# Attention blocks turned a quarter of a step later, and the small work of three engines re-placed

## The chip, the cores and the metric

The kernel runs on one core of a Trainium2 chip. The metric is the device time in microseconds (us) of one execution. The engines are TensorE (PE, its weight loads shown apart as PEld), VectorE (DVE), ScalarE (ACT), GpSimd (POOL) and SyncE (SP, which issues DMAs); they run at the same time and each runs its own instructions in the order in which they are written.

## The reference

One layer stack on a sequence of 1024 tokens of width 256. The change touches only the attention, which runs three times:

```python
x = x + L0_attn_a(_layernorm(x))        # a scan (state space) layer
x = x + L0_ffn(_layernorm(x))           # attention (32 q, 8 kv heads of 64) and 16 experts, top 4
x = x + L0_attn_b(_layernorm(x))        # attention alone
x = x + L0_ffn(_layernorm(x))
# each attention, causal, for each kv head k and its 4 query heads:
q, k, v = rope(h @ wq), rope(h @ wk), h @ wv
p = softmax(mask(q @ k.T / 8))
out += concat(p @ v) @ wo
```

## The kernel before

One call of `attention` is 64 steps: one kv head (a group of 4 query heads) and one tile of 128 query rows each. A tile t sees (t+1) x 128 keys, so a step is called w1 to w8 here by its width. From the first full group on, the order of steps repeats every eight: w5, w6, w1, w7, w2, w8, w3, w4 (`_TURN` holds the tiles, counted from 0). A loop in hardware runs 16 steps a turn; it turns between a w6 and a w1 step. All matrix work is in 32-bit floats split in a high and a low part.

A step n is written as four quarters s = 0..3, one for each query head. In quarter s, TensorE makes the scores of head s (`scores`, two bank pairs in turn, so head s waits until ScalarE has read head s-2), VectorE takes the row maximum (`maximum`), and ScalarE the exponentials (`prob`, L505). In between stand the later stages of earlier steps:

- Blocks. The probabilities of 128 keys and all 4 heads are one block, so a step of width w leaves w blocks. TensorE turns a block (`turn`, 4 transposes, two banks `pt` in turn), ScalarE copies its high part (`pT_hi`), VectorE subtracts to get the low part (`pT_lo`), and only then is the bank free for the block after next. TensorE then meets the block with V (`values`, two matmuls that add up in the bank `o_ps`). `QUARTERS` says how many blocks of a tile belong to each of four parts. Before, step n turns the blocks of step n-1, part s in quarter s. V meets the last part of step n-2 in quarter 0, parts 0 and 1 of n-1 in quarter 2, and part 2 in quarter 3.
- The bank `shared`. Four users take it in turn within each step: `turn_qk` (the transposes of q and k of step n+1) with its two readers, ScalarE (`qT`, `kT` high parts) and VectorE (`split_qk`, the low parts); `project` (q, k, v of step n+3) with ScalarE's `qkv_raw`; and `output` (the product with wo for step n-4, and the turned reciprocals for step n-3) with VectorE's `oT` (called norm here) and its addition to the residual (called add). Each user waits for the readers of the user before.
- Small work. ScalarE takes `o_ps` out to `o_all` (from where SyncE moves it by four DMAs and GpSimd packs it), and copies the high part of `oT` (L471), of which GpSimd makes the low part for `output`.

Of the kernel before, what the change touches and what calls it, by code (L numbers as in the profile page):

```python
# [106 lines left out]
def normalise(c, src, layer, rms_eps, w_cols, hT, dst, splits=None, meanwhile=None):  # L107
# [7 lines left out]
    with ExitStack() as ctx:  # L115
# [18 lines left out]
        with nc.Block() as block:  # L134
# [105 lines left out]
QUARTERS = {1: (0, 1, 0, 0), 2: (0, 1, 1, 0), 3: (1, 1, 1, 0), 4: (1, 1, 1, 1),  # L240
            5: (1, 2, 1, 1), 6: (1, 2, 1, 2), 7: (2, 2, 1, 2), 8: (2, 2, 2, 2)}


def attention(c, h_parts, w, acc):
# [25 lines left out]
    with ExitStack() as ctx:  # L270
# [23 lines left out]
        def real(n, it):  # L294
            return it is not None or 0 <= n < STEPS
# [18 lines left out]
        def turning(n, s):  # L314

            return n - 1, s

        def used(n, s):

            return ((n - 2, (3,)), (n - 1, ()), (n - 1, (0, 1)), (n - 1, (2,)))[s]  # L320
# [21 lines left out]
        with nc.Block() as block:  # L342
            @block.tensor
            def _(pe):
# [71 lines left out]
                def turn(m, part, it):  # L416
                    for b, j in blocks(m, part):
                        if j == 0:
                            pe.wait_ge(exp_done, at(exp_done, m, G, it))
                        if it is not None or b >= 2:  # L420
                            pe.wait_ge(lo_done, at_block(lo_done, b - 2, it))
                        for h in range(G):
                            ins = pe.transpose(pt[b % 2][:, h * P:(h + 1) * P],  # L423
                                               prob[m % 2][:, h, j * P:(j + 1) * P], c.ident[:, :])
                        ins.then_inc(t_done, 1)

                def values(m, part, it):
                    V, last = vv[group(m) % 2], tile(m)
                    for b, j in blocks(m, part):
# [11 lines left out]
                def step(n, it):  # L441
                    for s in range(4):
                        if real(n, it):
                            scores(n, s, it)
                        if s == 0 and real(n + 1, it):
                            turn_qk(n, it)
                        if s == 2 and real(n + 3, it):
                            project(n, it)
                        if s == 3 and (real(n - 4, it) or real(n - 3, it)):
                            output(n, it)  # L450
                        m, part = turning(n, s)
                        if real(m, it):
                            turn(m, part, it)
                        m, parts = used(n, s)
                        if real(m, it):
                            for part in parts:
                                values(m, part, it)
# [3 lines left out]
            def _(a):  # L461
# [3 lines left out]

                def step(n, it):
                    for s in range(4):
                        if s == 0 and real(n - 4, it):
                            m = n - 4
                            a.wait_ge(norm_done, at(norm_done, m, 1, it))  # L470
                            a.activation(oT_parts[0][:, :], oT[:, :], ACT.Copy).then_inc(ohi_done, 1)  # L471
                        if s == 2 and real(n + 3, it):
                            m = n + 3
                            a.wait_ge(proj_done, at(proj_done, m, 1, it))
                            if real(m - 2, it):
                                a.wait_ge(rope_done, at(rope_done, m - 2, 1, it))
                            a.activation(raw[m % 2][:, :], shared[:, 0:GW], ACT.Copy).then_inc(raw_done, 1)  # L477
                        m, part = turning(n, s)
                        if real(m, it):
                            for b, j in blocks(m, part):  # L480
                                a.wait_ge(t_done, at_block(t_done, b, it))
                                if it is not None or b >= RING:
                                    a.wait_ge(pv_done, at_block(pv_done, b - RING, it))
                                a.activation(pT_hi[:, b % RING, :], pt[b % 2], ACT.Copy).then_inc(hi_done, 1)  # L484
                        if s == 0 and real(n + 1, it):
                            m = n + 1
                            t = tile(m)
                            a.wait_ge(tq_done, at(tq_done, m, 1, it))
                            for x in range(2):
                                half = slice(x * HD, (x + 1) * HD)  # L490
                                a.activation(qT[m % 2][half, :, x, :],
                                             shared[half, 0:2 * P].rearrange("p (j n) -> p j n", j=PAIRS), ACT.Copy,
                                             scale=float(HD) ** -0.5)
                            a.activation(kT[group(m) % 2][:, 0, t * P:(t + 1) * P], shared[:, 2 * P:3 * P],  # L494
                                         ACT.Copy).then_inc(qhi_done, 1)
                        if s == 1 and real(n - 2, it):
                            m = n - 2
                            a.wait_ge(pv_done, at_block(pv_done, last_block(m), it))
                            if real(m - 1, it):
                                a.wait_ge(crossed, at(crossed, m - 1, 64, it))  # L500
                            a.activation(o_all[:, :, :, :].rearrange("p j x n -> p (j x n)"), o_ps, ACT.Copy).then_inc(o_evac, 1)
                        if real(n, it):
                            width = (tile(n) + 1) * P
                            a.wait_ge(max_done, at(max_done, n, s + 1, it))
                            a.activation(prob[n % 2][:, s, 0:width], s_of(s)[:, 0:width], ACT.Exp,  # L505
                                         bias=nmax[:, s:s + 1], scale=1.0,
                                         accum_out=sums[:, n % 2, s:s + 1]).then_inc(exp_done, 1)
                        if s == 3:
                            for part, t, freed in ((0, 1, proj_done), (1, 6, op_done)):
                                g = split_group(n, t, it)  # L510
                                if g is not None:
                                    if g >= 2 or it is not None:
                                        a.wait_ge(freed, at(freed, 8 * g - 7, 1, it))
                                    a.wait_ge(w.loaded[part], w.at(w.loaded[part], g, 16, it))
                                    a.activation(w.parts[part][g % 2][0][:, :, :], w.raw[part][:, :, :],
                                                 ACT.Copy).then_inc(w.hi_done[part], 1)
# [3 lines left out]
            def _(v):  # L520
# [17 lines left out]

                def step(n, it):
                    for s in range(4):  # L540
                        if real(n, it):
                            maximum(n, s, it)
                        if s == 3 and real(n - 3, it):
                            m = n - 3
                            v.wait_ge(rc_done, at(rc_done, m, 1, it))
                            v.wait_ge(pack_done, at(pack_done, m, 1, it))
                            if real(m - 1, it):
                                v.wait_ge(olo_done, at(olo_done, m - 1, 1, it))
                            v.tensor_tensor(oT[:, :], rec_ps, packed[m % 2][:, :, :].rearrange("p j n -> p (j n)"),
                                            ALU.mult).then_inc(norm_done, 1)  # L550
                        if s == 3 and real(n - 4, it):
                            m = n - 4
                            v.wait_ge(op_done, at(op_done, m, 1, it))
                            v.tensor_tensor(acc[:, tile(m), :], acc[:, tile(m), :], op_ps, ALU.add).then_inc(add_done, 1)
                        m, part = turning(n, s)
                        if real(m, it):
                            for b, j in blocks(m, part):
                                v.wait_ge(hi_done, at_block(hi_done, b, it))
                                v.tensor_tensor(pT_lo[:, b % RING, :], pt[b % 2], pT_hi[:, b % RING, :].bitcast(F32),  # L559
                                                ALU.subtract).then_inc(lo_done, 1)  # L560
                        if s == 0 and real(n + 1, it):
                            split_qk(n + 1, it)
# [1110 lines left out]
```

## Time and profile before

| | us |
|---|---|
| median of 3 runs | 3112.47 (3096.34 to 3117.96) |
| profiled execution | 3106.89 |
| its span | 3105.1 |
| start of the first and the last exponentials of the three attentions | 420 to 1063, 1423 to 2072, 2132 to 2772 |

| engine | busy us | share of the span |
|---|---|---|
| TensorE matmuls | 2737.6 | 88% |
| TensorE weight loads | 2249.5 | 72% |
| VectorE | 2088.6 | 67% |
| ScalarE | 1825.7 | 59% |
| GpSimd | 1370.4 | 44% |

Matmuls overlap each other, so their busy time counts a matmul's way through the array as work even when nothing follows it. The three attentions fill about 1930 us of the span; the rest (scan, experts, norms) is the same code in both kernels.

### The profile page before, as it was taken

What the parts mean: (1) busy time and instruction counts of PE and PEld (TensorE: products, weight loads), DVE (VectorE), ACT (ScalarE), POOL (GpSimd) and SP (SyncE); (2) the same over time, 40 slices, a digit from 0 to 9 for tenths busy, and PEclk for the clock granted to TensorE, in tenths of its full rate; (3) what the DMA queues carried; (4) which work ended last, traced back from release to release, by engine and by line L of the source; (5) the groups of instructions that cost most, each with busy time, mean ns of one, the idle gap of its engine ahead of it and who ended that gap; (6) DMA issues with size and microseconds to landing.
All of it is one profiled execution on the core that took longest, in us unless ns stands there. A gap on an engine that the chain in (4) does not pass through costs nothing. (4 is left out here: it accounts for less than half of the span.)

```text
span 3105.1 us, 53815 instructions
## 1 busy us (share of the span) xinstructions
PE 2737.6 (88%) x16338; PEld 2249.5 (72%) x16338; DVE 2088.6 (67%) x3886; ACT 1825.7 (59%) x4085; POOL 1370.4 (44%) x2173
## 2 busy tenths in 40 slices
PE   6699869999999879987999999986999999987998
PEld 3466557777777668876777777765777777766887
DVE  4544557777777656675777777765777777765666
ACT  3222157777777633336777777765777777763333
POOL 1455455555555221215555555525555555521121
PEclk9666779999999979997999999997999999997999
DMA  1000011111111111100111111111111111111110
GB/s 49 1 1 0 12 26 33 37 35 36 36 35 28 24 52 50 51 26 23 37 34 37 33 36 35 28 24 35 37 37 34 37 34 37 28 25 51 51 51 24
DMA packets 126827, 100.94 MB, mean 33 GB/s; under 512 B 14304, under 2 KB 115552, under 8 KB 126560
## 3 DMA queue, kind: packets, MB, share of 16 engines
q1 hardware_dynamic: 126560, 97.68, 12.3%
q8 instruction: 131, 2.15, 0.3%
q14 instruction: 136, 1.11, 0.1%
HBM read 46.25 MB, written 1.05 MB: 15 GB/s over the span
## 5 line engine op out<-in xcount | busy, mean ns | idle before, releaser
L559 DVE TENSOR_TENSOR pT_lo<-banks,pT_hi 128x512 fp32r<-128x512 f32 x864 | 572.8, 686 | 275.1 <-ACT pT_hi L484 273.5
L484 ACT ACTIVATE pT_hi<-banks 128x512 fp32r<-128x512 f32 x864 | 493.1, 599 | 345.8 <-PE banks L423 343.4
L523 DVE TENSOR_REDUCE nmax<-banks 128x1 f32<-128x768 f32 (+7 forms) x768 | 577.1, 752 | 134.9 <-PE banks L357 123.9
L355 PE MATMUL banks<-kT,qT 128*128 128x512 f32 (+3 forms) x2304 | 569.3, 356 | 73.9 <-ACT prob L505 72.0
L505 ACT ACTIVATE prob<-banks,nmax 128x768 f32<-128x768 f32 (+7 forms) x768 | 570.9, 743 | 85.3 <-DVE nmax L523 84.9
L423 PE MATMUL banks<-ident,prob 128*128 128x128 f32 x3456 | 505.0, 277 | 56.9 <-DVE pT_lo L559 43.3
L355 PEld LDWEIGHTS banks<-kT,qT 128*128 128x128 f32 x2304 | 413.3, 190 | 188.6 <-ACT prob L505 103.0
L608 POOL TENSOR_TENSOR rope_a<-qkv_raw,rope 128x320 f32<-128x320 f32 x192 | 168.7, 879 | 701.0 <-ACT qkv_raw L477 701.0
L423 PEld LDWEIGHTS banks<-ident,prob 128*128 128x128 f32 x3456 | 386.1, 141 | 105.8 <-DVE pT_lo L559 68.6
L435 PE MATMUL banks<-pT_hi,v 128*128 128x512 f32 x864 | 378.0, 438 | 0.0
L438 PE MATMUL banks<-pT_lo,v 128*128 128x512 f32 x864 | 341.0, 395 | 0.7 <-DVE pT_lo L559 0.7
L925 POOL TENSOR_TENSOR w_lo<-w_raw,w_hi 128x1536 fp32r<-128x1536 f32 x30 | 105.3, 3508 | 406.4 <-ACT w_hi L855 406.4
L531 DVE SCALAR_TENSOR_TENSOR qT<-banks,qT 64x256 fp32r<-64x256 f32 x384 | 162.2, 422 | 92.8 <-ACT kT L494 84.5
L830 PE MATMUL banks<-h_hi,w_hi 128*128 128x512 f32 x512 | 202.2, 395 | 13.8 <-PEq L680 13.8
L628 POOL TENSOR_TENSOR oT_lo<-oT,oT_hi 128x256 fp32r<-128x256 f32 x192 | 141.1, 735 | 141.0 <-ACT oT_hi L471 138.4
L830 PE MATMUL banks<-h_lo,w_hi 128*128 128x512 f32 x512 | 201.8, 394 | 0.0
L830 PE MATMUL banks<-h_hi,w_lo 128*128 128x512 f32 x512 | 201.0, 393 | 0.0
L869 ACT ACTIVATE hid_hi<-hid 128x512 fp32r<-128x512 f32 x128 | 80.9, 632 | 197.0 <-DVE hid L890 197.0
L637 POOL TENSOR_TENSOR o_packed<-o_main,o_rest 128x256 f32<-128x256 f32 x192 | 141.3, 736 | 110.6 <-DMA o_rest<-o_all 110.6
L377 PE MATMUL banks<-wqkv_hi,h_hi 128*128 128x384 f32 x384 | 152.7, 398 | 38.3 <-POOL wqkv_lo L596 18.7
L438 PEld LDWEIGHTS banks<-pT_lo,v 128*128 128x128 f32 x864 | 164.2, 190 | 20.1 <-DVE pT_lo L559 3.3
L357 PE MATMUL banks<-causal,ident 128*128 128x128 bf16 x768 | 178.0, 232 | 0.0
(193 smaller groups left out, 5912.6 us busy)
## 6 DMA issues: line engine op xcount, KB each, us to landing
o_main<-o_all SPq DMA_DIRECT2D x384, 64.0 KB, 2.0
o_rest<-o_all SPq DMA_DIRECT2D x384, 64.0 KB, 2.0
w_raw<-in_experts SPq DMA_DIRECT2D x32, 768.0 KB, 4.2
wqkv_raw<-in_ffn_wqkv SPq DMA_DIRECT2D x16, 384.0 KB, 3.1
wo_raw<-in_ffn_wo SPq DMA_DIRECT2D x16, 256.0 KB, 2.7
wqkv_raw<-in_attn_wqkv SPq DMA_DIRECT2D x8, 384.0 KB, 3.0
wo_raw<-in_attn_wo SPq DMA_DIRECT2D x8, 256.0 KB, 2.9
mb_w_in<-in_w_in SPq DMA_DIRECT2D x1, 1344.0 KB, 7.6
```

What stands on the lines that cost most here:

```text
L355: pe.matmul(s_ps[:, lo:hi], qT[n % 2][:, h // 2, h % 2, :], kT[par][:, part, lo:hi], start=part == 0, stop=part == 1 and hi < width)
L357: pe.matmul(s_ps[:, width - P:width], c.ident16[:, :], c.causal16[:, :], start=False, stop=True).then_inc(s_done, 1)
L423: ins = pe.transpose(pt[b % 2][:, h * P:(h + 1) * P], prob[m % 2][:, h, j * P:(j + 1) * P], c.ident[:, :])
L435: pe.matmul(o_ps, V[:, j, 1:3, :].rearrange("p a d -> p (a d)"), pT_hi[:, b % RING, :], start=j == 0, stop=False)
L438: pe.matmul(o_ps, V[:, j, 0:2, :].rearrange("p a d -> p (a d)"), pT_lo[:, b % RING, :], start=False, stop=j == last).then_inc(pv_done, 1)
L484: a.activation(pT_hi[:, b % RING, :], pt[b % 2], ACT.Copy).then_inc(hi_done, 1)
L505: a.activation(prob[n % 2][:, s, 0:width], s_of(s)[:, 0:width], ACT.Exp, bias=nmax[:, s:s + 1], scale=1.0, accum_out=sums[:, n % 2, s:s + ...
L523: v.tensor_reduce(nmax[:, h:h + 1], s_of(h)[:, 0:(tile(n) + 1) * P], AX.X, ALU.max, negate=True).then_inc(max_done, 1)
L531: v.scalar_tensor_tensor(out=qT[m % 2][other, :, x, :], in0=shared[half, 0:2 * P].rearrange("p (j n) -> p j n", j=PAIRS), scalar=float(HD) ...
L559: v.tensor_tensor(pT_lo[:, b % RING, :], pt[b % 2], pT_hi[:, b % RING, :].bitcast(F32), ALU.subtract).then_inc(lo_done, 1)
L608: g.tensor_tensor(ra[:, :, :], src, ax(rope[:, 0, t, :], 5), ALU.mult)
L830: ins = pe.matmul(banks[:, 2 * (unit % 2) + mat, :], W[wp][:, mat, k, m * P:(m + 1) * P], H[hp][:, k, s * 512:(s + 1) * 512], start=n == 0 ...
```

## The change

Step n now turns part 3 of step n-2 in quarter 0 and parts 0, 1 and 2 of step n-1 in quarters 1, 2 and 3. V follows a quarter behind: parts 2 and 3 of n-2 in quarters 0 and 1, parts 0 and 1 of n-1 in quarters 2 and 3. `QUARTERS` is new to suit. TensorE turns one block ahead of the scores in quarters 0 and 2. `output` goes from behind the scores to the end of quarter 3. On ScalarE, the copy `o_all` goes behind the exponentials of quarter 1, `oT`'s high part from the start of the step into quarter 2, and `qkv_raw` from the start of quarter 2 to the start of quarter 3. On VectorE, `split_qk` goes from quarter 0 to quarter 1, and norm and add to the end of quarter 3. No instruction of work is added or taken away.

```diff
-QUARTERS = {1: (0, 1, 0, 0), 2: (0, 1, 1, 0), 3: (1, 1, 1, 0), 4: (1, 1, 1, 1),
-            5: (1, 2, 1, 1), 6: (1, 2, 1, 2), 7: (2, 2, 1, 2), 8: (2, 2, 2, 2)}
+QUARTERS = {1: (0, 0, 0, 1), 2: (0, 1, 0, 1), 3: (0, 1, 1, 1), 4: (1, 1, 1, 1),
+            5: (1, 1, 1, 2), 6: (1, 1, 2, 2), 7: (1, 2, 2, 2), 8: (1, 2, 3, 2)}
...
-        def turning(n, s):
-            return n - 1, s
-        def used(n, s):
-            return ((n - 2, (3,)), (n - 1, ()), (n - 1, (0, 1)), (n - 1, (2,)))[s]
+        def turning(n, s, it):
+            m, part = (n - 1, s - 1) if s else (n - 2, 3)
+            return [(m, b, j) for b, j in blocks(m, part)] if real(m, it) else []
+        def meeting(n, s, it):
+            m, part = (n - 1, s - 2) if s >= 2 else (n - 2, s + 2)
+            return [(m, b, j) for b, j in blocks(m, part)] if real(m, it) else []
...
                 def step(n, it):
...
+                    some = turning(n, 0, it)
+                    turn(some[:1], it)
+                    if real(n, it):
+                        scores(n, 0, it)
+                    turn(some[1:], it)
+                    if real(n + 1, it):
+                        turn_qk(n, it)
+                    values(meeting(n, 0, it), it)
...
+                        scores(n, 1, it)
+                    turn(turning(n, 1, it), it)
+                    values(meeting(n, 1, it), it)
...
+                    turn(some[:1], it)
+                    if real(n, it):
+                        scores(n, 2, it)
+                    if real(n + 3, it):
+                        project(n, it)
+                    turn(some[1:], it)
+                    values(meeting(n, 2, it), it)
...
+                        scores(n, 3, it)
+                    turn(some[:1], it)
+                    values(meeting(n, 3, it), it)
+                    turn(some[1:], it)
+                    if real(n - 4, it) or real(n - 3, it):
+                        output(n, it)
```

ScalarE's and VectorE's steps are written out in the same way; their new order is shown by the rows below.

TensorE, the last quarter of a w3 step (the blocks are those of the w8 step before it), before:

```order
L355 MATMUL banks<-kT,qT 128x384 x2
L357 MATMUL banks<-causal,ident 128x128
...
L405 MATMUL banks<-wo_hi,oT_hi 128x256
...
L412 MATMUL banks<-ident,rec_rows 128x128 x2
L421 REGISTER_ALU
L423 MATMUL banks<-ident,prob 128x128 x4
...
L438 MATMUL banks<-pT_lo,v 128x512
L350 REGISTER_ALU
L355 MATMUL banks<-kT,qT 128x512 x2
```

and of the change:

```order
L357 MATMUL banks<-kT,qT 128x384 x2
L359 MATMUL banks<-causal,ident 128x128
L423 REGISTER_ALU
L425 MATMUL banks<-ident,prob 128x128 x4
L437 MATMUL banks<-pT_hi,v 128x512
...
L407 MATMUL banks<-wo_hi,oT_hi 128x256
...
L414 MATMUL banks<-ident,rec_rows 128x128 x2
L423 REGISTER_ALU
L425 MATMUL banks<-ident,prob 128x128 x4
L352 REGISTER_ALU
L357 MATMUL banks<-kT,qT 128x512 x2
```

`output` (L405 and L412, now L407 and L414) now stands behind the blocks and V, right before the first block and the first scores of the next step.

ScalarE, quarters 2 and 3 of a w4 step, before:

```order
L505 ACTIVATE prob,sums<-banks,nmax 128x512
L474 REGISTER_ALU
L477 ACTIVATE qkv_raw<-banks 128x384
L481 REGISTER_ALU
L484 ACTIVATE pT_hi<-banks 128x512
```

and of the change:

```order
L512 ACTIVATE o_all<-banks 128x512
L485 REGISTER_ALU
L488 ACTIVATE pT_hi<-banks 128x512
L532 ACTIVATE oT_hi<-oT 128x256
L492 REGISTER_ALU
L493 ACTIVATE prob,sums<-banks,nmax 128x512
L539 REGISTER_ALU
L542 ACTIVATE qkv_raw<-banks 128x384
L485 REGISTER_ALU
```

`qkv_raw`, which frees the shared bank for `output`, now comes behind the exponentials of quarter 2.

VectorE, the end of a step, before:

```order
L523 TENSOR_REDUCE nmax<-banks 128x1
L545 REGISTER_ALU
L549 TENSOR_TENSOR oT<-banks,o_packed 128x256
L554 TENSOR_TENSOR u_res<-u_res,banks 128x256
L558 REGISTER_ALU
L559 TENSOR_TENSOR pT_lo<-banks,pT_hi 128x512
```

and of the change:

```order
L602 RECIPROCAL rec<-sums 128x4
L578 REGISTER_ALU
L579 TENSOR_TENSOR pT_lo<-banks,pT_hi 128x512
...
L610 TENSOR_TENSOR oT<-banks,o_packed 128x256
L615 TENSOR_TENSOR u_res<-u_res,banks 128x256
L559 REGISTER_ALU
L560 TENSOR_REDUCE nmax<-banks 128x1
```

Norm and add (L549 and L554, now L610 and L615) stand behind the low parts and ahead of the next step's first maximum.

## Rows read from the trace of the kernel before

**Rows 1.** Busy time by engine over one round of eight steps, TensorE clock, DMA share.
```profile
695.01:776.36 81.35, 75.91 (x480) 63.40 (x480) 61.13 (x116) 62.37 (x152) 44.45 (x82) 1.00 0.15 35
```

**Rows 2.** The same columns for five steps of it: w7, w2, w8, w3, w4.
```profile
725.30:734.97 9.67, 8.42 (x56) 6.90 (x54) 7.19 (x13) 8.57 (x20) 5.67 (x10) 1.00 0.14 30
734.97:745.12 10.15, 9.98 (x62) 8.51 (x61) 7.44 (x15) 7.36 (x21) 5.85 (x11) 1.00 0.12 26
745.12:755.81 10.69, 9.88 (x61) 7.49 (x59) 8.49 (x14) 9.01 (x20) 6.99 (x13) 1.00 0.19 51
755.81:767.30 11.49, 11.48 (x73) 9.36 (x72) 8.58 (x17) 8.22 (x23) 5.18 (x10) 1.00 0.11 24
767.30:776.36 9.06, 8.34 (x55) 6.84 (x53) 6.66 (x13) 6.79 (x19) 5.16 (x10) 1.00 0.15 32
```

**Rows 3.** The same for two w6 steps, one at a turn of the hardware loop.
```profile
1625.90:1639.70 13.80, 9.70 (x66) 8.16 (x64) 8.22 (x15) 8.51 (x20) 5.17 (x10) 1.00 0.11 25
705.13:716.02 10.89, 9.69 (x66) 8.26 (x65) 8.13 (x15) 8.44 (x21) 5.20 (x10) 1.00 0.11 24
```

**Rows 4.** TensorE's longest wait in the round of rows 1: total us, times, longest us.
```profile
PEld banks L355 <- ACT prob L505: 3.3, 5, 1.5
```

**Rows 5.** ScalarE's and VectorE's instructions in that round, by line and shape.
```profile
L484 ACT ACTIVATE pT_hi<-banks 128x512 fp32r<-128x512 f32 x36 | 20.5, 599 | 14.1 <-PE banks L423 14.1
L505 ACT ACTIVATE prob<-banks,nmax 128x128 f32<-128x128 f32 x4 | 1.5, 374 | 0.0
L505 ACT ACTIVATE prob<-banks,nmax 128x1024 f32<-128x1024 f32 x4 | 4.5, 1114 | 1.2 <-DVE nmax L523 1.2
L491 ACT ACTIVATE qT<-banks 64x256 fp32r<-64x256 f32 x16 | 6.0, 375 | 0.5 <-PE banks L389 0.4
L494 ACT ACTIVATE kT<-banks 128x128 fp32r<-128x128 f32 x9 | 2.5, 278 | 0.1
L501 ACT ACTIVATE o_all<-banks 128x512 f32<-128x512 f32 x8 | 4.9, 610 | 0.0
L477 ACT ACTIVATE qkv_raw<-banks 128x384 f32<-128x384 f32 x8 | 3.9, 492 | 0.9 <-PE banks L377 0.7
L471 ACT ACTIVATE oT_hi<-oT 128x256 fp32r<-128x256 f32 x8 | 3.3, 417 | 0.0
L559 DVE TENSOR_TENSOR pT_lo<-banks,pT_hi 128x512 fp32r<-128x512 f32 x36 | 23.9, 686 | 11.7 <-ACT pT_hi L484 11.7
L523 DVE TENSOR_REDUCE nmax<-banks 128x1 f32<-128x128 f32 x4 | 1.1, 284 | 0.2 <-PE banks L357 0.2
L523 DVE TENSOR_REDUCE nmax<-banks 128x1 f32<-128x1024 f32 x4 | 4.9, 1220 | 0.1
L531 DVE SCALAR_TENSOR_TENSOR qT<-banks,qT 64x256 fp32r<-64x256 f32 x16 | 6.8, 422 | 2.1 <-ACT kT L494 1.7
L536 DVE TENSOR_TENSOR kT<-banks,kT 128x128 fp32r<-128x128 f32 x8 | 2.3, 292 | 0.1
L549 DVE TENSOR_TENSOR oT<-banks,o_packed 128x256 f32<-128x256 f32 x8 | 3.4, 422 | 2.2 <-PE banks L412 2.2
```

**Rows 6.** TensorE's matmuls in order of time: start, length, line.
```profile
761.55 0.37 PE L405 MATMUL banks<-wo_hi,oT_hi 128*128 128x256 f32 x1
...
762.57 1.04 PE L423 MATMUL banks<-ident,prob 128*128 128x128 f32 x8
...
763.91 0.39 PE L435 MATMUL banks<-pT_hi,v 128*128 128x512 f32 x1
...
764.37 0.61 PE L355 MATMUL banks<-kT,qT 128*128 128x512 f32 x2
...
764.89 0.28 PE L389 MATMUL banks<-ident,qk 128*128 128x128 f32 x1
...
768.74 0.41 PE L377 MATMUL banks<-wqkv_hi,h_hi 128*128 128x384 f32 x1
...
769.88 0.60 PE L423 MATMUL banks<-ident,prob 128*128 128x128 f32 x4
```

More of the change, by code:

```diff
@@ L414, in output, with turn @@
                         ins.then_inc(rc_done, 1)
-                def turn(m, part, it):
-                    for b, j in blocks(m, part):
+                def turn(some, it):
+                    for m, b, j in some:
                         if j == 0:
@@ L425, in turn, with values @@
                         ins.then_inc(t_done, 1)
-                def values(m, part, it):
-                    V, last = vv[group(m) % 2], tile(m)
-                    for b, j in blocks(m, part):
+                def values(some, it):
+                    for m, b, j in some:
+                        V, last = vv[group(m) % 2], tile(m)
                         if j == 0:
@@ L441, in step @@
                 def step(n, it):
[L442 to L457, printed above, removed]
+                    some = turning(n, 0, it)
[10 more added lines that the diff above has]
+                    values(meeting(n, 1, it), it)
+                    some = turning(n, 2, it)
+                    turn(some[:1], it)
+                    if real(n, it):
+                        scores(n, 2, it)
[3 more added lines that the diff above has]
+                    values(meeting(n, 2, it), it)
+                    some = turning(n, 3, it)
+                    if real(n, it):
+                        scores(n, 3, it)
[4 more added lines that the diff above has]
+                        output(n, it)
                 spans(pe, step)
@@ L464, in _ @@
                     a.activation(w.parts[part][0][0][:, :, :], w.raw[part][:, :, :], ACT.Copy).then_inc(w.hi_done[part], 1)
-                def step(n, it):
[L467 to L516, printed above, removed]
@@ new lines, in high_parts, with exponential @@
+                def high_parts(some, it):
+                    for m, b, j in some:
+                        a.wait_ge(t_done, at_block(t_done, b, it))
+                        if it is not None or b >= RING:
+                            a.wait_ge(pv_done, at_block(pv_done, b - RING, it))
+                        a.activation(pT_hi[:, b % RING, :], pt[b % 2], ACT.Copy).then_inc(hi_done, 1)
+                def exponential(n, h, it):
+                    width = (tile(n) + 1) * P
+                    a.wait_ge(max_done, at(max_done, n, h + 1, it))
+                    a.activation(prob[n % 2][:, h, 0:width], s_of(h)[:, 0:width], ACT.Exp,
+                                 bias=nmax[:, h:h + 1], scale=1.0,
+                                 accum_out=sums[:, n % 2, h:h + 1]).then_inc(exp_done, 1)
@@ new lines, in qk_high @@
+                def qk_high(m, it):
+                    t = tile(m)
+                    a.wait_ge(tq_done, at(tq_done, m, 1, it))
+                    for x in range(2):
+                        half = slice(x * HD, (x + 1) * HD)
+                        a.activation(qT[m % 2][half, :, x, :],
+                                     shared[half, 0:2 * P].rearrange("p (j n) -> p j n", j=PAIRS), ACT.Copy,
+                                     scale=float(HD) ** -0.5)
+                    a.activation(kT[group(m) % 2][:, 0, t * P:(t + 1) * P], shared[:, 2 * P:3 * P],
+                                 ACT.Copy).then_inc(qhi_done, 1)
@@ new lines, in take_out @@
+                def take_out(m, it):
+                    a.wait_ge(pv_done, at_block(pv_done, last_block(m), it))
+                    if real(m - 1, it):
+                        a.wait_ge(crossed, at(crossed, m - 1, 64, it))
+                    a.activation(o_all[:, :, :, :].rearrange("p j x n -> p (j x n)"), o_ps, ACT.Copy).then_inc(o_evac, 1)
+                def step(n, it):
+                    high_parts(turning(n, 0, it), it)
+                    if real(n + 1, it):
+                        qk_high(n + 1, it)
+                    if real(n, it):
+                        exponential(n, 0, it)
+                    high_parts(turning(n, 1, it), it)
+                    if real(n, it):
+                        exponential(n, 1, it)
+                    if real(n - 2, it):
+                        take_out(n - 2, it)
+                    some = turning(n, 2, it)
+                    high_parts(some[:1], it)
+                    if real(n - 4, it):
+                        m = n - 4
+                        a.wait_ge(norm_done, at(norm_done, m, 1, it))
+                        a.activation(oT_parts[0][:, :], oT[:, :], ACT.Copy).then_inc(ohi_done, 1)
+                    high_parts(some[1:], it)
+                    if real(n, it):
+                        exponential(n, 2, it)
+                    if real(n + 3, it):
+                        m = n + 3
+                        a.wait_ge(proj_done, at(proj_done, m, 1, it))
+                        if real(m - 2, it):
+                            a.wait_ge(rope_done, at(rope_done, m - 2, 1, it))
+                        a.activation(raw[m % 2][:, :], shared[:, 0:GW], ACT.Copy).then_inc(raw_done, 1)
+                    high_parts(turning(n, 3, it), it)
+                    if real(n, it):
+                        exponential(n, 3, it)
+                    for part, t, freed in ((0, 1, proj_done), (1, 6, op_done)):
+                        g = split_group(n, t, it)
+                        if g is not None:
+                            if g >= 2 or it is not None:
+                                a.wait_ge(freed, at(freed, 8 * g - 7, 1, it))
+                            a.wait_ge(w.loaded[part], w.at(w.loaded[part], g, 16, it))
+                            a.activation(w.parts[part][g % 2][0][:, :, :], w.raw[part][:, :, :],
+                                         ACT.Copy).then_inc(w.hi_done[part], 1)
@@ L537, in split_qk @@
                                     K[:, 0, t * P:(t + 1) * P].bitcast(F32), ALU.subtract).then_inc(qlo_done, 1)
-                def step(n, it):
[L540 to L562, printed above, removed]
-                        if s == 2 and real(n - 1, it):
-                            m = n - 1
-                            v.wait_ge(exp_done, at(exp_done, m, G, it))
-                            v.reciprocal(rec[:, m % 4, :], sums[:, m % 2, :]).then_inc(rec_done, 1)
```

35 lines of the change are left out of this document (added).

## The prediction

> **What bounds the kernel now.** I read the busy times of one round of eight steps first. TensorE's matmuls count as busy for 75.9 of 81.35 us, ScalarE for 62.4, VectorE for 61.1, and the clock is granted in full (1.00, so 2.4 GHz) [rows 1]. The reader is to see three engines loaded alike, with TensorE ahead. TensorE's busy time hides much of its waiting, so I next take from its matmuls' start times what each piece costs when it is fed [rows 6]: two turned blocks 0.79 (762.57 to 763.36, where V starts), with the change to and from V some 0.45 a block; V 0.46 a block (763.91 to 764.37); the scores of 512 keys 0.52 (764.37 to 764.89), so about 0.115 for each 128 keys and 0.05; `output` 1.02 (761.55 to 762.57), taken as 0.97; `project` 1.14 (768.74 to 769.88), of which I count 0.09 to the block behind it and 1.05 here; the three transposes of q and k 0.35, like three quarters of a block. A step with scores of width s, T blocks turned and V blocks met then costs TensorE 0.46 s + 0.45 T + 0.46 V + 2.55, where 2.55 is 1.05 + 0.97 + 0.35 and 4 x 0.05. Over a round, s, T and V each add to 36, which gives 16.6 + 16.2 + 16.6 + 20.4 = 69.8 us. The round takes 81.35, so TensorE waits 11.6 us in each, twice what its busy time shows. 0.24 of every wait is the drain of the last matmul before the reader may start, which the busy time counts as work.
>
> The Trainium skill says the same of such rows (Perfetto Trace Analysis, Identifying the Most-Contended Engine): matmul busy time judges badly how near a kernel is to its limit, since matmuls are pipelined. By busy time a change of order could win 5.4 us a round at most; by the start times 11.6. The trace bears out the second.
>
> **Where it waits.** The one wait of TensorE that leads is for the exponentials [rows 4]. It comes from the order: step n turns the blocks of step n-1 in its first quarter, and these need the last exponentials of n-1, which stand behind the last high parts of the step before. The load is uneven too. Before, a w2 step has 7 blocks to turn and a w3 step 8, and a w7 step one, so a w3 step takes 11.49 us at PE busy 11.48, while w7 takes 9.67 for 6.7 us of fed TensorE work [rows 2].
>
> **The step written out by hand.** I set the instructions of one step after another, each engine in its order, each starting when its engine is free and what it waits for is done. The durations are those of [rows 5]: a high part 0.60, 0.55 where another follows; exponentials 0.37 for 128 keys to 1.11 for 1024, with 0.08 for reading their sum; the high parts of q and k 2 x 0.375 + 0.28 = 1.04; `o_all` 0.61; `qkv_raw` 0.49; `oT`'s high part 0.42; a low part 0.69 (0.65 in a row); maxima 0.28 to 1.22; `split_qk` 2 x 0.42 + 0.29 = 1.15 with gaps; norm 0.42, and add taken as 0.35 behind it. From TensorE to a reader I take 0.25 after the last matmul's issue, and between other engines 0.05. I first did this for the kernel before, on five steps in a row, from the exponentials of head 0 to the next. It gave 9.7, 9.8, 10.9, 11.75 and 9.05 for w7, w2, w8, w3, w4; the trace has 9.67, 10.15, 10.69, 11.49, 9.06 [rows 2]. The sums are 51.2 and 51.06. A single step is off by up to 0.35, the sum by 0.3%. That is why I trust the method for the changed order, where no row exists.
>
> **The change, part by part.**
> *Blocks a quarter later, new quarters.* Nothing is added. What moves is the load: blocks turned in w5, w6, w1, w7, w2, w8, w3, w4 were 4, 5, 6, 1, 7, 2, 8, 3 and become 4, 4, 6, 2, 6, 3, 7, 4; blocks met by V become 4, 4, 5, 4, 4, 5, 4, 6. Fed TensorE work by the formula becomes 8.5, 8.95, 8.0, 8.5, 8.0, 9.9, 8.9, 8.95: the same sum, but even. The wait for the last exponentials of n-1 goes: the first block that needs them now stands behind the scores of head 1. In the hand order they are done about 2 us earlier. What is late next is below.
> *V a quarter behind.* V always finds its low part done, save 0.1 to 0.6 us where two blocks share a part (w2, w3).
> *`o_all` after the exponentials of head 1.* V of step n-1 starts in quarter 2, behind the scores of head 2 and `project`, some 2 us after ScalarE can take it out. Cost nothing; without `project` there it would cost about 0.6. Its four DMAs and GpSimd's pack end before the next step's norm by some 5 us.
> *`split_qk` in quarter 1.* It stands behind the maximum of head 1, and `project` waits for it. In a w5 step: scores of head 1 done at 2.8, maximum to 3.66, `split_qk` to 4.85, while TensorE is through with T, V, T and the scores of head 2 at 4.55: 0.4 lost. Over the round 0.4 to 0.7 in each step, about 3.5 in all.
> *`qkv_raw` in quarter 3.* `output` waits for it. In most steps 0.1. In w7 and w8 steps, which have few blocks between `project` and `output`, ScalarE's wide exponentials (about 1.1 each) stand before it. I get 0.8 in w7 and 0.9 in w8.
> *Norm and add at the end.* The next transposes of q and k wait for them: 0.25 + 0.42 + 0.35 + 0.1 = 1.1 after `output`, against 0.45 for the block ahead and the scores of head 0. Short scores leave 0.1 to 0.35 open; about 1.0 a round.
> *`oT`'s high part in quarter 2.* GpSimd's low part takes about 0.75 and `output` comes over 2 us later. Cost nothing.
> *Block ahead of the scores.* It fills the time in which the scores would wait. More changes between transposes and other matmuls are in the 0.45.
>
> The hand order for the change gives w5 9.1, w6 9.5, w1 8.2, w7 10.1, w2 9.4, w8 11.1, w3 10.8, w4 9.3: 77.5 us a round against 81.35, a gain of 3.85. The waits left are 7.8 of 11.6.
>
> **The sum.** A call has 64 steps. Seven rounds (w5 of the first group to w4 of the last) follow the pattern; the first four and the last four steps gain nothing by my count, since there the widths are not mixed and TensorE or ScalarE is full. So 3 calls x 7 rounds x 3.85 = 81 us. At the end of each call two more blocks are turned a step later, with a chain of block, high part, low part and V behind: 1 us a call, 3 in all. The gain is 78 us: span 3105.1 to about 3027, profiled time 3106.9 to about 3029. The median shown (3112.5) lies 5.6 above the profiled execution, so the median becomes 3112.5 - 78 = 3034. The runs shown spread over 22 us, so about 1% is what a measurement of this kernel tells from none.
>
> **Bounds.** No row shows the changed order. The ends: all 11.6 us of waits gone (21 x 11.6 = 244, time 2868), and the ring below. The hand order's own error, 0.3% on the sum and 3% on single steps, is 5 to 15 us. Between them I take the hand order, as it is nearest to measured steps. The loop's turn is another unknown: a w6 step takes 10.89 us, and 13.80 at one turn [rows 3]; the loop is entered or turned nine times, at most 26 us by this row. The edit could change that by 10 us either way.
>
> **Rivals.**
> *A, the waits nearly vanish.* If releases come a little earlier than I set them, `split_qk` and `qkv_raw` cost nothing and the round is 74: 21 x 7.35 = 154, less 3, time about 2961. For it: TensorE's fed work is only 69.8. Against it: the chain on the shared bank is long, and it was no shorter in the hand order that fitted before.
> *B, little change.* The shared bank is one ring: transposes of q and k, high, low, `project`, `qkv_raw`, `output`, norm, add, transposes again. Each hop stands behind a maximum or an exponential. The change hangs three TensorE restarts on it in each step, where before most were covered. If each is 0.15 us longer than I take it, 3 x 0.15 x 168 steps = 76 us, and the gain is gone: time about 3110.
> *C, slower by the same ring.* From 0.15 a hop the sign turns. At 0.3 it costs 151 us: 3034 + 151 = 3185. Against it: the ring is the same before, with the same hops in the hand order that fits the rows to 0.3% [rows 2].
> *D, the clock.* The clock is 1.00 throughout the round [rows 1], with 11.6 us of waits spread in pieces under 2 us; the change makes them shorter and more. If each step ran a tenth at the lower level of 1.2 GHz, the fed 69.8 would grow by 7 a round, and the time to about 3180. The Trainium skill knows a clock that swings where short idle times between groups of matmuls follow the PSUM banks (TensorE: Matmul & The Clock Gate, A second HAM failure mode: psum-queue depth-cycling); by that rule it would, by the row above it hardly will.
> *E, the change does not do what it says.* The written order shows the move on all three engines, so I leave it out.
>
> **How the numbers follow.** The forecast (3000 to 3080) has 0.66, A 0.14, B 0.12, C 0.06, D 0.02. Faster by over 1% is the forecast and A, 0.80; within 1% is B, 0.12; slower by over 1% is C and D, 0.08. The range of eight in ten takes in the forecast, the near side of A and of B: 2980 to 3088.
>
> **What would show it.** A round of 77.5 us with the clock at 1.00; w3 under 11.0, w4 and w7 no faster than before; the wait for the exponentials under 1 us a round; new waits of `project` for the low part of k (3 us), of `output` for `qkv_raw` (2) and of the transposes for norm or add (1). The transposes' wait at 1 us a step would speak for C; a round of 74 for A. I am wrong if the engines' loads are as I set them and yet one hop of the ring is longer, or if the loop's turns grow.

## The result and the profile after

The changed kernel takes 2987.41 us (median of 4 runs, 2978.70 to 2996.24) against 3114.66 before: a ratio of 0.9603, 95% interval 0.955 to 0.9656. That is 127 us less. The forecast was 78 less; the time lies below the forecast's own band (3000 to 3080) and 7 us above the low end of the wider range (2980 to 3088). The profiled execution took 2979.88 us, its span is 2978.1, 127.0 below the span before.

The busy times over one round of eight steps after the change, counted as in [rows 1] (stretch and its length, then PE, PEld, DVE, ACT and POOL busy, clock, DMA share, GB/s), then the five steps w7, w2, w8, w3, w4 that answer to [rows 2], and a w6 step at a turn of the loop, which answers to [rows 3]:

```profile
666.92:743.06 76.14, 74.14 (x482) 63.03 (x482) 61.73 (x117) 62.14 (x151) 44.42 (x82) 1.00 0.16 37
...
694.40:703.75 9.35, 8.21 (x52) 6.58 (x50) 6.79 (x13) 7.39 (x17) 4.82 (x10) 1.00 0.14 31
703.75:713.87 10.12, 9.84 (x65) 8.61 (x66) 8.00 (x17) 8.40 (x23) 7.95 (x13) 1.00 0.12 26
713.87:723.63 9.76, 9.61 (x58) 7.33 (x57) 8.32 (x14) 7.86 (x17) 5.26 (x11) 1.00 0.23 55
723.63:734.08 10.45, 10.29 (x68) 8.55 (x67) 8.77 (x18) 8.81 (x23) 5.73 (x11) 1.00 0.12 26
734.08:743.06 8.98, 8.87 (x58) 7.34 (x57) 6.62 (x14) 6.70 (x18) 5.14 (x10) 1.00 0.14 30
...
752.21:766.90 14.69, 10.78 (x69) 9.76 (x67) 8.71 (x17) 8.65 (x21) 5.19 (x10) 0.88 0.12 23
```

The same work of every engine now fits in 76.14 us instead of 81.35, at the same clock. Of these five steps w3 fell most, from 11.49 to 10.45, then w8 from 10.69 to 9.76 and w7 from 9.67 to 9.35; w2 and w4 stayed. Of the whole round w6 fell most, from 10.89 to 9.45, and w5 fell from 10.11 to about 9.15. The loop's turn got dearer: the one shown takes 14.69 for a w6 step that takes 9.45 elsewhere. It is the dearest of the six; the others took 11.88 to 13.10. TensorE stands still for 3.8 us there, and right before it starts again the granted clock falls to the lower level (0.50 of full, so 1.2 GHz):

```profile
762.53:765.95 3.42, 3.12 (x15) 3.13 (x16) 0.95 (x2) 1.19 (x3) 0.00 (x0) 0.50 0.03 10
```

The 0.88 of the row above is the mean over the whole step.

Waits in the same round (engine and line, what ended the wait; total us, times, longest), which answer to [rows 4]:

```profile
ACT pT_hi L488 <- PE banks L425: 7.8, 18, 0.7
...
PEld banks L379 <- DVE kT L573: 1.8, 5, 0.7
...
PEld banks L407 <- ACT qkv_raw L542: 0.9, 2, 0.5
...
PEld banks L357 <- ACT prob L493: 0.2, 1, 0.2
```

The scores' wait for the exponentials is nearly gone (0.2, before 3.3), `project` waits 1.8 for the low part of k, `output` 0.9 for `qkv_raw`. ScalarE waits for a turned block 7.8 us a round; before it was 14.1 [rows 5]. That row tells what ScalarE lacks, but it does not rank the kernels: one of the experiments below has 5.0 there and a round of 80.9.

Where the 127 us of span went, from the starts of the exponentials of head 0 of all 192 steps in both traces:

| part | us |
|---|---|
| 21 rounds, 81.33 to 76.1 each | -109.8 |
| first four steps of the three calls, 87.1 to 79.2 together | -7.9 |
| last w5, w6 and w7 steps, 31.96 to 28.37 a call | -10.8 |
| longer w6 and w1 steps where the loop is entered or turned, 13.3 to 25.7 together | +12.4 |
| all before the first exponentials (the scan, same code): 420.0 to 409.4 | -10.6 |
| sum | -126.7 |

The row of the scan is no work of the change. The first exponentials start anywhere from 409 to 432 us in the traces of this study, whatever the attention's order; that alone is as wide as the spread of the runs. Within a trace a round repeats to 0.1 us, the first and last of a call and those with a loop turn aside, so the experiments below are read by such a round.

### The profile page after: what moved, and what is told of

It reads as the page before. It is cut to its first block and busy times, and to the rows that moved or that the text cites. A ratio compares the mean times of both kernels' runs of the same rounds, so it can differ in the third digit from the quotient of the medians.

```text
span 2978.1 us, 53806 instructions
## 1 busy us (share of the span) xinstructions
PE 2695.7 (91%) x16338; PEld 2240.7 (75%) x16338; DVE 2102.7 (71%) x3886; ACT 1823.2 (61%) x4085; POOL 1371.2 (46%) x2173
## 3 DMA queue, kind: packets, MB, share of 16 engines
HBM read 46.25 MB, written 1.05 MB: 16 GB/s over the span
## 5 line engine op out<-in xcount | busy, mean ns | idle before, releaser
L579 DVE TENSOR_TENSOR pT_lo<-banks,pT_hi 128x512 fp32r<-128x512 f32 x864 | 586.6, 686 | 135.5 <-ACT pT_hi L488 130.1
L488 ACT ACTIVATE pT_hi<-banks 128x512 fp32r<-128x512 f32 x864 | 520.3, 603 | 212.8 <-PE banks L425 210.0
L357 PE MATMUL banks<-kT,qT 128*128 128x512 f32 (+3 forms) x2304 | 576.8, 359 | 6.7 <-ACT prob L493 6.7
L425 PE MATMUL banks<-ident,prob 128*128 128x128 f32 x3456 | 527.0, 275 | 20.5 <-issue 15.5
L357 PEld LDWEIGHTS banks<-kT,qT 128*128 128x128 f32 x2304 | 407.3, 192 | 70.3 <-ACT prob L493 11.9
L425 PEld LDWEIGHTS banks<-ident,prob 128*128 128x128 f32 x3456 | 396.9, 142 | 65.3 <-issue 18.4
L437 PE MATMUL banks<-pT_hi,v 128*128 128x512 f32 x864 | 387.9, 449 | 3.8 <-issue 2.5
L437 PEld LDWEIGHTS banks<-pT_hi,v 128*128 128x128 f32 x864 | 165.4, 191 | 15.0 <-issue 4.6
```

The lines of the kernel that those rows point to most:

```text
L357: pe.matmul(s_ps[:, lo:hi], qT[n % 2][:, h // 2, h % 2, :], kT[par][:, part, lo:hi], start=part == 0, stop=part == 1 and hi < width)
L425: ins = pe.transpose(pt[b % 2][:, h * P:(h + 1) * P], prob[m % 2][:, h, j * P:(j + 1) * P], c.ident[:, :])
L437: pe.matmul(o_ps, V[:, j, 1:3, :].rearrange("p a d -> p (a d)"), pT_hi[:, b % RING, :], start=j == 0, stop=False)
```

## The experiments

Each is given with the length of its round: before 81.35, changed 76.1. Where no ratio stands, the kernel ran once and only its round is read.

**The old split.** The changed kernel with the old `QUARTERS`.

> The changed kernel with the old split of a tile's blocks into parts. The blocks still turn a quarter later, so the load stays even (3 to 6 blocks a step). Theory (even load and the wait for the last exponentials gone make the gain): a round of eight steps stays near 77, at most 1 us above the 76.1 of the changed kernel. Rival (the new split itself makes the gain): 79 or more.

Round 79.3, ratio 0.9807 (0.9754 to 0.9859). Between the two: the new split is worth 3.2 of the 5.2 us, more than the 1 I allowed. w2 takes 11.4 us and w3 11.95, though with the old split these steps turn only 5 and 6 blocks, with the new one 6 and 7. TensorE waits for the low part of the block before last 3.8 us a round, against 0.4. Both waits (2.0 in w2, 1.8 in w3) are in quarter 1, where the old split has two blocks of the w7 and w8 tiles and the new one has one.

**Blocks alone.** The kernel before with

```diff
-            return n - 1, s
+            return (n - 1, s - 1) if s else (n - 2, 3)
...
-            return ((n - 2, (3,)), (n - 1, ()), (n - 1, (0, 1)), (n - 1, (2,)))[s]
+            return (n - 1, (s - 2,)) if s >= 2 else (n - 2, (s + 2,))
```

and the new `QUARTERS`.

> The kernel before with only the blocks turned a quarter later, V a quarter behind, and the new split. All small work stays where it was. Theory: this alone gives most of the gain, a round of 77 to 78.5 against 81.35 before. Rival (the places of the small work make it): 80 or more.

Round 79.8, ratio 0.9915 (0.9887 to 0.9943). The even load and the later blocks by themselves give 1.5 of the 5.2 us; my theory had a gain two to three times as large. The w3 step even grew, from 11.49 to 12.13. The scores' wait for the exponentials is not gone, it is 3.7 where it was 3.3 [rows 4]:

```profile
PEld banks L355 <- ACT prob L505: 3.7, 7, 0.8
```

**Small work alone.** The kernel before with `output` at the end of the step, ScalarE's and VectorE's small work at the places of the change, and the blocks as before.

> The kernel before with only the small work moved (output at the end of the step; on ScalarE o_all, oT high part and qkv_raw later; on VectorE split_qk in quarter 1, norm and add last). Blocks, V and split as before. Theory: the wait for the last exponentials stays and the shared bank's chain grows, so a round of 82 to 84, no faster than before. Rival (the small work makes the gain): 79 or less.

Round 87.7, ratio 1.0442 (1.0386 to 1.0497): 6.3 us a round worse, more than I gave it. TensorE waits for the low part of k 3.6 us and for norm 2.5.

**No block ahead.** The changed kernel with

```diff
-                    some = turning(n, 0, it)
-                    turn(some[:1], it)
                     if real(n, it):
                         scores(n, 0, it)
-                    turn(some[1:], it)
+                    turn(turning(n, 0, it), it)
```

and the same in quarter 2, where `project` stands between.

> The changed kernel with no block turned ahead of the scores in quarters 0 and 2. Theory: ahead of the scores a block hides 0 to 0.3 us of waiting in a few steps only, so a round of 76.3 to 77. Rival (it carries the gain): 78 or more.

Round 83.15, ratio 1.0134 (1.0078 to 1.0191): slower than the kernel before. The rival named the direction, but neither had this size. Without this one edit all the others together cost 1.8 us a round. The waits of that round:

```profile
ACT pT_hi L484 <- PE banks L425: 18.0, 18, 1.8
DVE pT_lo L575 <- ACT pT_hi L484: 15.3, 20, 2.0
...
PEld banks L379 <- DVE kT L569: 3.1, 7, 0.7
PEld banks L407 <- ACT qkv_raw L538: 2.8, 5, 0.9
...
PEld banks L357 <- ACT prob L489: 2.1, 4, 0.7
PEld banks L440 <- DVE pT_lo L575: 1.8, 4, 0.5
...
PEld banks L425 <- DVE pT_lo L575: 1.0, 3, 0.4
```

ScalarE waits 18.0 us for turned blocks instead of 7.8. It runs in order, so what stands behind these blocks comes later too. On TensorE the 7 us are spread over four waits: `output` waits 1.9 us more for `qkv_raw` (0.9 in the changed kernel), the scores 1.9 more for the exponentials (0.2), `project` 1.3 more for the low part of k (1.8), and transposes and V 1.9 more for low parts (0.9).

**A block ahead in quarter 2 alone.**

> The changed kernel with a block ahead of the scores in quarter 2 alone, none in quarter 0. My first theory is down: a block ahead of the scores is worth 7.0 us a round (83.15 without, 76.1 with), not under 1. New theory: it feeds ScalarE, which otherwise waits for its next block behind the scores and project (1.05 us), so quarter 2 carries most: a round of 77 to 79. Rival (quarter 0 carries it, as the transposes of q and k stand there): 80 or more.

Round 76.45, under the 77 to 79 of the theory and far from its rival. Of the 7.0 us the place in quarter 2 carries 6.65; that in quarter 0 adds only 0.35 to it. In quarter 2 the block would otherwise stand behind the scores and six matmuls of `project`, and behind it on ScalarE stand oT's high part, the exponentials and `qkv_raw`. In quarter 0 only the scores are in the way. No kernel with a block ahead in quarter 0 alone was run.

**Blocks and a block ahead, small work as before.** The kernel of "blocks alone" with a block ahead in quarters 0 and 2.

> The kernel before with the blocks a quarter later, the new split and a block ahead of the scores in quarters 0 and 2, but all small work where it was. If the small work's move only costs (alone it made the round 6.3 us longer), this round is under 76. If it has a part in the gain once the blocks are later, the round is 77 to 79.

Round 78.65: the small work's places, which cost 6.3 alone, gain 2.55 once the blocks are later and one is ahead. With "blocks alone" and "no block ahead" this makes a square, all four with later blocks and the new split:

| round, us | no block ahead | a block ahead |
|---|---|---|
| small work as before | 79.8 | 78.65 |
| small work as in the change | 83.15 | 76.1 |

The block ahead is worth 1.15 us a round with the one order of the small work and 7.0 with the other; the small work's places cost 3.35 without it and gain 2.55 with it. The step to 76.1 also holds two moves on TensorE that the list of the change does not name: the transposes of q and k stand behind both blocks of quarter 0, and V stands between the blocks of quarter 3. The scores' wait for the exponentials, 3.7 without the block ahead, is

```profile
PEld banks L355 <- ACT prob L507: 1.1, 4, 0.4
```

**`qkv_raw` early.** The changed kernel with ScalarE's `qkv_raw` moved from behind the exponentials of quarter 2 to ahead of them.

> The changed kernel with ScalarE's qkv_raw ahead of the exponentials of quarter 2 instead of behind them. Theory as predicted (output waits for qkv_raw in w7 and w8 steps, 0.9 us a round by the trace): a round 0.5 to 1 us shorter, 75.1 to 75.6. Rival (ScalarE's order there is full and only shifts): 76 to 76.5.

Round 76.0, as the rival had it. The wait of `output` for it is gone from the list, and the w8 step is 0.28 shorter, but w3 is 0.2 longer. The wait that I had priced at 0.9 was worth 0.1.

**`output`, norm and add early.** The changed kernel with `output` right behind the scores of quarter 3, norm and add right behind the maximum.

> The changed kernel with output right behind the scores of quarter 3, norm and add right behind its maximum, as before the change. Theory (the shared bank's chain is at its limit, output would now wait for qkv_raw with nothing to do meanwhile): a round of 78 to 80. Rival (the chain has slack): 76.1 to 76.6.

Round 82.6, 6.5 us more and beyond my 80. The waits:

```profile
ACT pT_hi L488 <- PE banks L425: 15.0, 16, 1.9
...
DVE oT L605 <- PE banks L414: 5.7, 8, 1.1
...
PEld banks L407 <- ACT qkv_raw L542: 4.1, 8, 0.9
```

`output` now waits for `qkv_raw` in every step (8 times, 4.1 us), and what stands behind it on TensorE is the next block, for which ScalarE waits 15.0 us. VectorE waits 5.7 us for the turned reciprocals, with low parts behind.

**`output`, norm and add late in the kernel with blocks later and a block ahead.**

> The kernel before with the blocks later, the new split, a block ahead in quarters 0 and 2, and now output at the end of the step with norm and add last on VectorE; ScalarE's small work and split_qk where they were. Without the last two the round was 78.65; the changed kernel has 76.1. Theory (of the small work only output's place counts, since right behind the scores it waits for the bank with nothing to do): 75.8 to 76.6. Rival (ScalarE's and split_qk's places count too): 77.2 or more.

Round 80.9, so 2.25 us worse than without that move; the theory fell. Its trace has a wait at the head of ScalarE's step that the kernels before and after the change do not have:

```profile
ACT oT_hi L473 <- DVE oT L563: 3.4, 5, 1.2
```

**oT's high part late too,** in quarter 2, without the hardware loop (which leaves rounds alone, see the next two).

> The kernel of the last but two runs (blocks later, new split, a block ahead, output, norm and add last), and now ScalarE's high part of oT from the start of the step into quarter 2; no hardware loop. My last theory is down: output's place alone made the round 80.94, not 76. In its trace ScalarE waits 3.4 us a round at the start of the step for norm, with all its high parts queued behind. New theory (output, norm and oT's high part only work as a set): a round of 76 to 77.5. Rival (qkv_raw, o_all or split_qk must move too): 79 or more.

Round 81.7, ratio 0.9947 (0.9924 to 0.997). The wait for norm is gone and the round is no shorter: the second theory fell as well. What is left between this kernel and the changed one, and makes 5.6 us, is: `qkv_raw` ahead of the high parts of quarter 2, where ScalarE waits 2.9 us a round for `project` with blocks behind it; V between the blocks of quarter 3 in the change, where here all blocks come first (TensorE waits 3.6 us for low parts in that quarter, against 0.4); the transposes of q and k, here ahead of the second block of quarter 0; oT's high part, here behind all blocks of quarter 2; `o_all`, `split_qk`, and VectorE's reciprocals, which the change moves from quarter 2 to quarter 3. I have not parted these.

**No hardware loop.** In both kernels

```diff
-            loops = STEPS // BODY - 1
-            for n in range(-3, FIRST):
+            for n in range(-3, STEPS + 4):
                 program(n, None)
-            with eng.Fori(0, loops, 1) as it:
...
```

> The changed kernel with the 64 steps of each call written out, without the hardware loop. Rounds stay at 76.1. Theory (the longer w6 and w1 steps at the loop's six backward turns, 25 us in all, come from the jump): 18 to 25 us less, about 2965. Rival (they come from code that must be fetched anyway): no gain, or longer steps elsewhere.

> The kernel before without the hardware loop in the same way. Theory: its turns cost some 12 us, so about 3102 against 3113; the changed order then gains some 138 us against it. Rival: no gain.

The changed kernel without the loop takes 2969.44 us, ratio to before 0.9549 (0.9499 to 0.9598); the kernel before without it 3096.15, ratio 0.9966 (0.9939 to 0.9993). Rounds are 76.1 and 81.35 as with the loop, and no w6 step is longer than another: in the changed kernel that goes from 14.69 back to 9.45. So it is the loop's turn that costs, not the amount of code. From the first exponentials to the w8 step that ends the first call the changed order takes 588.8 us without the loop and 595.8 with it; over the three calls 1764.1 and 1787.3, so 23.2 us, and for the order before 1891.6 and 1903.6, so 12.0. By the medians the loop costs 18 us after the change and 14 before, but these compare different sets of runs, and after the change the two intervals overlap. The changed order without the loop has the lowest median here.

## Why the prediction was right, and where not

*What bounds the kernel.* Right. The same fed work fits in 76.14 us, and the 69.8 us worked out from the start times leave 6.3 of waits, before 11.6. Busy time would have allowed 5.4 us of gain at most. The gain of 5.2 stays under that, so the size alone does not decide. What does is that the busy time itself fell from 75.91 to 74.14 with the same matmuls, and to 73.65 in the kernel with the old split: it held waiting, as the start times said. One figure beside it was wrong: a w7 step before meets three blocks with V, so its fed work by my formula is 7.6 us and not 6.7. The load was uneven even so.

*Where it waited.* I read [rows 4] wrongly. The 3.3 us are waits of the scores (L355), all five of them of head 2, whose bank is free only when ScalarE has read head 0. The wait I described, of a block for the last exponentials of the step before, is another row of the same round, and small:

```profile
PEld banks L423 <- ACT prob L505: 1.0, 2, 0.8
```

*The round.* The hand order gave 77.5, the trace has 76.1; the gain is 5.2 us where I had 3.85, which is 29 of the 49 us that the forecast lacks. This term was mis-sized. From the end of one `output` to the end of the next the hand order has 9.1, 9.5, 8.2, 10.1, 9.4, 11.1, 10.8 and 9.3 for w5, w6, w1, w7, w2, w8, w3 and w4. The trace, from the start of the last matmul of L414 to that of the next step, has 9.1, 9.4, 8.3, 10.0, 9.4, 10.7, 10.0 and 9.4. Six steps are within 0.1; w8 and w3 are 0.4 and 0.8 too long. ScalarE in that w3 step shows one cause (start, length):

```profile
723.63 0.58 ACT L493 ACTIVATE prob<-banks,nmax 128x384 f32<-128x384 f32 x1
724.10 0.20 ACT L493 ACTIVATION_READ_ACCUMULATOR prob<-banks,nmax 128x1 f32 x1
724.19 0.60 ACT L488 ACTIVATE pT_hi<-banks 128x512 fp32r<-128x512 f32 x1
724.67 0.59 ACT L493 ACTIVATE prob<-banks,nmax 128x384 f32<-128x384 f32 x1
725.13 0.22 ACT L493 ACTIVATION_READ_ACCUMULATOR prob<-banks,nmax 128x1 f32 x1
725.22 0.61 ACT L512 ACTIVATE o_all<-banks 128x512 f32<-128x512 f32 x1
725.70 0.62 ACT L488 ACTIVATE pT_hi<-banks 128x512 fp32r<-128x512 f32 x1
726.18 0.45 ACT L532 ACTIVATE oT_hi<-oT 128x256 fp32r<-128x256 f32 x1
726.80 0.60 ACT L488 ACTIVATE pT_hi<-banks 128x512 fp32r<-128x512 f32 x1 [0.17 <-PE banks L425]
727.29 0.58 ACT L493 ACTIVATE prob<-banks,nmax 128x384 f32<-128x384 f32 x1
727.76 0.20 ACT L493 ACTIVATION_READ_ACCUMULATOR prob<-banks,nmax 128x1 f32 x1
727.85 0.49 ACT L542 ACTIVATE qkv_raw<-banks 128x384 f32<-128x384 f32 x1
728.22 0.61 ACT L488 ACTIVATE pT_hi<-banks 128x512 fp32r<-128x512 f32 x1
```

A high part is 0.60 long, but the next instruction starts 0.48 behind its start; `o_all` 0.61 and 0.48; `qkv_raw` 0.49 and 0.37. I had set one behind the other by their full lengths (0.55 for a block behind a block). From the exponentials of head 0 to the high part behind `qkv_raw` the trace takes 4.6 us, a wait of 0.17 among them; by full lengths (0.66 for each of the three exponentials and its sum, 0.60 for each of the three high parts, 0.61, 0.42 and 0.49) the same nine instructions take 5.3. That is of the size of the 0.8; that it makes all of it is not shown. The fit to the old order showed less than I made of it: w8 and w3 were 0.2 to 0.3 too long there as well, w2 0.35 too short, and the sum of five steps hid it.

*Blocks a quarter later.* The blocks' own wait for the last exponentials (1.0) went with it, but blocks and split alone gave 1.5 us, and the scores' wait stayed at 3.7. That it stood at 0.2 in the end, under the 1 us I had named as a sign, came from the block ahead and the small work's places, not from the mechanism I gave: that sign was met by luck.

*Block ahead.* Named, and left without a price. Without it the changed kernel loses 7.0 us a round, nearly all in quarter 2, and with the small work as before it is worth 1.15. My hand order held it, so the sum did, but the parts as I listed them did not say so. What I wrote, that it fills the time in which the scores would wait, is a part of it: that wait is 1.9 of the 7, and went from 3.7 to 1.1 with the small work as before. The rest are waits for what ScalarE and VectorE do later when ScalarE gets its block later.

*`split_qk`, `qkv_raw`, norm and add.* `project` waits 1.8 us a round where I had about 3.5, `output` 0.9 where I had 1.7 and more, and the transposes of q and k do not wait for norm or add (I had 1.0). B and C needed these waits longer than I took them; they were shorter, so both are down. The ring has no slack even so: with `output`, norm and add early the round is 6.5 us longer. D is down as well: the clock is 1.00 throughout the round, with waits of TensorE of up to 0.7 us spread over it. The Trainium skill's rule of a clock that swings with short idle times (TensorE: Matmul & The Clock Gate, A second HAM failure mode: psum-queue depth-cycling) did not show here. In the attentions' rounds the clock fell only at turns of the loop. A named the right direction (a round of 74), and the truth lies between it and the forecast.

*First and last steps.* I gave them no gain; they gave 18.7 us. The last w5, w6 and w7 steps went from 31.96 to 28.37 a call; with blocks alone they take 28.7, so there the later blocks bring nearly all of it. "The widths are not mixed there" was true of the scores and no reason against the gain. The 1 us a call that I set for the later end fits: from the last exponentials of a call to the first of the next, or to the end of the span, it takes 0.7, 0.7 and 1.0 us more.

*The loop's turns.* Inside what I allowed in kind, not in size: 12.4 us lost against my 10 either way. The 10.6 us of the scan in the profiled difference are its own. The turns' loss hid some of what the round and the first and last steps gained beyond my count.

Left open is which of the small places makes the 5.6 us between the kernel with oT's high part late and the change.

## What to carry to other kernels

When three engines pass blocks around in order, ask of each place in the order of the fullest engine what it feeds. One block of 0.45 us put ahead of a 1.05 us product was worth 6.65 us a round here, and all other edits together lost time without it. Edits of an order are not a sum: with the small work as before the blocks ahead are worth 1.15 in place of 7.0, and the small work's places cost 6.3 us alone and gain 2.55 with the rest, so they have to be tried as a set. Before explaining a wait, look at whose line it is: the one I explained was another instruction's. In a schedule by hand, set instructions of one engine by the distance of their starts, not by their lengths, and fit single steps, not only the sum.

## What the runs showed that I had not expected

A turn of the hardware loop costs 0.8 to 4.2 us before the change and 2.7 to 5.5 after it; with the entries that is 13.3 us in all against 25.7. Written out, the same code has none of it. The cost goes with the clock. Before, TensorE stood still for 1.2 to 1.7 us at four turns, the clock stayed at 1.00, and they cost 0.8 to 1.3; at two it stood still for 2.4 and 2.5 us, the granted clock then fell to 0.50 for a while, and they cost 4.0 and 4.2. After, one turn at 1.00 cost 2.7 (pause 2.4 us) and five with such a fall 4.1 to 5.5 (pauses 2.1 to 3.8 us). Why more turns fall after the change is not shown. ScalarE's instructions on 128x512 from PSUM overlap their neighbours by 0.12 us (0.60 long, 0.48 apart).
